# The second row's four down products of the FFN in two parts and three passes

### What does this kernel compute?

```python
xf = x.reshape(-1, x.shape[-1])
up = jnp.einsum('td,fd->tf', xf, W_up)
gate = jax.nn.silu(jnp.einsum('td,fd->tf', xf, W_gate))
h = gate * up
y = jnp.einsum('tf,df->td', h, W_down)
...
x = _layernorm(x + attn(x))
x = _layernorm(x + ffn(x))
```

### What does the change do?

ACT rounds each tile of row 1's gated values (`h_rounded`) and each tile of the down weights (`down_rounded`) to fp32r, and DVE makes the rests (`h_rest`, `down_rest`) in the place of the tiles themselves. The rounded parts lie in tiles that the Mamba part no longer uses. Both run during row 1's gate and up projections. Row 1's down products take three fp32r matmuls for each of the 11 tiles in place of one float32 matmul, and wait for each tile's rests by semaphores of their own. Row 0's down products stay as they were.

```diff
-        xc = sb("xc", [P, 2, CT, S])
-        sg = sb("sg", [P, 2, XT, S])
+        xc_lo, xc = sb_shared(("xc_lo", [P, 2, CT, S], F32R), ("xc", [P, 2, CT, S], F32))
+        sg_lo, sg = sb_shared(("sg_lo", [P, 2, XT, S], F32R), ("sg", [P, 2, XT, S], F32))
...
+        h_lo = [xc_lo[:, 0, t, :] for t in range(CT)] + [sg_lo[:, 0, 4, :]]
+        h_hi = [xc_lo[:, 1, t, :] for t in range(FT - XT, CT)] + [wo[:, 1, t, :] for t in range(FT - XT, XT - 1)]
+        down_lo = [sg_lo[:, 1, t, :] for t in range(XT)] + [xc_lo[:, 1, t, :] for t in range(FT - XT)]
+        down_hi = [wo[:, 0, t, :] for t in range(XT)] + [wo[:, 1, t, :] for t in range(FT - XT)]
...
@@ in block.scalar
-            evacuate([("f", FT + i, x) for i in range(FT) for x in range(2)])
+            def down_rounded(t):
+                r = ff_rows(t)
+                if t == 0:
+                    act.wait_ge(down_in, 16 * FT)
+                    act.wait_ge(out_mm, NS)
+                act.activation(down_hi[t][0:r, :], down_tiles[t][0:r, :], ACT.Copy).then_inc(fw_hi, 1)
+
+            def h_rounded(i):
+                r = ff_rows(i)
+                act.wait_ge(f_dve, FT + i + 1)
+                act.activation(h_hi[i][0:r, :], h_tiles[i][0:r, :], ACT.Copy).then_inc(fh_hi, 1)
+
+            for i in range(FT):
+                evacuate([("f", FT + i, 0)])
+                if i:
+                    h_rounded(i - 1)
+                down_rounded(i)
+                evacuate([("f", FT + i, 1)])
+            h_rounded(FT - 1)
...
@@ in block.vector
+            def h_rest(i):
+                r = ff_rows(i)
+                dve.wait_ge(fh_hi, i + 1)
+                dve.tensor_tensor(h_lo[i][0:r, :], h_tiles[i][0:r, :], h_hi[i][0:r, :].bitcast(F32), ALU.subtract
+                                  ).then_inc(fh_lo, 1)
+
+            def down_rest(t):
+                r = ff_rows(t)
+                dve.wait_ge(fw_hi, t + 1)
+                dve.wait_ge(f_down, CPB)
+                dve.tensor_tensor(down_lo[t][0:r, :], down_tiles[t][0:r, :], down_hi[t][0:r, :].bitcast(F32),
+                                  ALU.subtract).then_inc(fw_lo, 1)
+
             for i in range(FT):
+                if i:
+                    h_rest(i - 1)
+                    down_rest(i - 1)
                 evacuate([("f", FT + i, x) for x in range(2)])
                 if i < CPB:
                     dve.wait_ge(f_res, i + 1)
                     layernorms(LN2 + i)
+            down_rest(FT - 1)
+            h_rest(FT - 1)
...
@@ in block.tensor
+            def down_split(job):
+                c = job[1]
+                tok = slice(c % CPB * P, (c % CPB + 1) * P)
+                ring_free(job)
+                for t in range(FT):
+                    r = ff_rows(t)
+                    pe.wait_ge(fh_lo, t + 1)
+                    pe.wait_ge(fw_lo, t + 1)
+                    for x, v in ((h_hi, down_hi), (h_hi, down_lo), (h_lo, down_hi)):
+                        mm = pe.matmul(bank(job)[:, :], x[t][0:r, tok], v[t][0:r, :],
+                                       start=(t == 0 and v is down_hi and x is h_hi),
+                                       stop=(t == FT - 1 and x is h_lo))
+                mm.then_inc(f_down, 1)
...
@@ in run
-                    else:
+                    elif job[1] < CPB:
                         down(job)
+                    else:
+                        down_split(job)
```

More of the change, by code:

```diff
@@ L124, in build @@
         down_tiles = [sg[:, 1, t, :] for t in range(XT)] + [xc[:, 1, t, :] for t in range(FT - XT)]
+        h_lo = [xc_lo[:, 0, t, :] for t in range(CT)] + [sg_lo[:, 0, 4, :]]
+        h_hi = [xc_lo[:, 1, t, :] for t in range(FT - XT, CT)] + [wo[:, 1, t, :] for t in range(FT - XT, XT - 1)]
+        down_lo = [sg_lo[:, 1, t, :] for t in range(XT)] + [xc_lo[:, 1, t, :] for t in range(FT - XT)]
+        down_hi = [wo[:, 0, t, :] for t in range(XT)] + [wo[:, 1, t, :] for t in range(FT - XT)]
+        assert len(h_hi) == len(h_lo) == len(down_hi) == len(down_lo) == FT
         par_in = sem("par_in")
@@ L207, in build @@
         f_down = sem("f_down")
+        fh_hi = sem("fh_hi")
+        fh_lo = sem("fh_lo")
+        fw_hi = sem("fw_hi")
+        fw_lo = sem("fw_lo")
         f_res = sem("f_res")
@@ L1143, in run @@
                         x1_transposed(job)
+                    elif job[1] < CPB:
+                        down(job)
                     else:
-                        down(job)
+                        down_split(job)
             def project_out(n):
```

### What does the profiler show before the change?

One profiled execution on the slowest core, in us unless ns is written; L12 is line 12 of the kernel. 1 busy time (PEld: TensorE's weight loads), 2 busy tenths in 40 slices (PEclk: granted clock), 3 DMA queues, 4 the chain that ended last, 5 costly groups with the idle time before them and its releaser, 6 DMA issues. The chain is left out here.

```text
span 1794.6 us, 26841 instructions
## 1 busy us (share of the span) xinstructions
PE 1743.1 (97%) x10160; PEld 1387.2 (77%) x10160; DVE 1345.2 (75%) x1626; ACT 1122.4 (63%) x1468; POOL 889.1 (50%) x643
## 2 busy tenths in 40 slices
PE   8889999999999999999999999999999999899998
PEld 7668788887878787778888887878788878686583
DVE  5688887888888988788887888888888888664112
ACT  4766757576766667676758676676667676551120
POOL 3344555554554655355555455555655455543140
PEclk9999999999999999999999999999999999999999
DMA  5653535354534435344635353434534343633130
GB/s 167 199 147 94 171 106 175 106 163 115 153 101 144 137 116 164 117 141 129 209 106 172 102 163 96 160 113 121 166 115 147 115 149 104 177 86 104 30 91 24
DMA packets 167344, 233.00 MB, mean 130 GB/s; under 512 B 26320, under 2 KB 98640, under 8 KB 167216
## 3 DMA queue, kind: packets, MB, share of 16 engines
q1 hardware_dynamic: 167216, 231.28, 42.7%
HBM read 224.94 MB, written 6.29 MB: 129 GB/s over the span
## 5 line engine op out<-in xcount | busy, mean ns | idle before, releaser
L1111 PE MATMUL ring<-hid,w 128*128 128x512 f32 (+1 forms) x3984 | 964.5, 396 | 10.0 <-DVE hid L1037 2.9
L1111 PEld LDWEIGHTS ring<-hid,w 128*128 128x128 f32 (+1 forms) x3984 | 738.5, 188 | 182.7 <-issue 27.3
L521 POOL TENSOR_TENSOR w<-w_room,w 128x512 fp32r<-128x512 f32 (+1 forms) x332 | 425.1, 1288 | 464.7 <-ACT w L628 463.5
L796 DVE SCALAR_TENSOR_TENSOR cacc<-ring,cpar,cacc 128x511 f32<-128x511 f32 (+2 forms) x480 | 358.7, 748 | 220.7 <-ACT cacc L638 208.2
L638 ACT ACTIVATE cacc<-ring,cpar 128x512 f32<-128x512 f32 x160 | 123.9, 774 | 214.1 <-PE ring L1111 210.2
L628 ACT ACTIVATE w<-w_room 128x512 fp32r<-128x512 f32 (+1 forms) x332 | 203.8, 620 | 16.5 <-DMA w_room<-w_pieces 9.6
L706 ACT ACTIVATE E<-E 128x1024 f32<-128x1024 f32 x128 | 135.2, 1057 | 101.3 <-DVE E L879 100.7
L646 ACT ACTIVATE xc<-cacc 128x512 f32<-128x512 f32 x160 | 100.9, 631 | 117.3 <-DVE cacc L796 117.2
L879 DVE TENSOR_TENSOR E<-E,pM 128x1024 f32<-128x1024 f32 x128 | 155.3, 1213 | 5.4 <-DMA E<-cs_rows 3.9
L557 POOL TENSOR_TENSOR yhl<-y,yhl 128x1024 fp32r<-128x1024 f32 x64 | 153.6, 2400 | 0.0
L887 DVE TENSOR_TENSOR E<-E,pM 128x1024 f32<-128x1024 f32 x128 | 149.9, 1212 | 0.0
(11 more groups left out here) (103 smaller groups left out, 2058.6 us busy)
## 6 DMA issues: line engine op xcount, KB each, us to landing
w_room<-w_pieces SPq DMA_DIRECT2D x288, 256.0 KB, 3.0
E<-cs_rows SPq DMA_DIRECT2D x128, 512.0 KB, 4.8
wo_room<-w_out SPq DMA_DIRECT2D x64, 512.0 KB, 5.4
ecsb<-ecs_rows SPq DMA_DIRECT2D x96, 256.0 KB, 4.5
w_room<-ffn_gate SPq DMA_DIRECT2D x20, 256.0 KB, 3.2
w_room<-ffn_up SPq DMA_DIRECT2D x20, 256.0 KB, 3.2
acc<-hid_rows SPq DMA_DIRECT2D x8, 256.0 KB, 4.2
stat_rows<-wo_room SPq DMA_DIRECT2D x1, 2048.0 KB, 8.2
```

The source lines that it names most:

```text
L521: pool.tensor_tensor(w[:, k, 1, :, 0:r], w_room[:, k, 1, :, 0:r], w[:, k, 0, :, 0:r].bitcast(F32), ALU.subtract).then_inc(w_lo, 1)
L796: dve.scalar_tensor_tensor(out=o, in0=bank(job)[:, 0:S - d], scalar=cpar[:, u % 2, t, TAPS - 1 - d:TAPS - d], in1=o, op0=ALU.mult, op1=ALU ...
L1111: mm = pe.matmul(bank(job)[0:r, :], w[:, wslot(job), x, k, 0:r], hid[:, v, k, :], start=(i == 0), stop=(i == len(passes) - 1))
```

### How long did it take before?

| | |
|---|---|
| time, median of 3 runs | 1798.39 us (1795.75 to 1799.84) |
| profiled execution: its own time, its span | 1796.4 us, 1794.6 us |
| PE busy, share of the span | 1743.1 us, 97% |
| DVE, ACT, POOL busy | 1345.2, 1122.4, 889.1 us |
| granted TensorE clock, mean | 0.993 |

### What was expected?

TensorE was taken to bound the kernel's end; 8.1 us from the three passes and the 0.76 us wait were together 8.8 us less, giving 1789.5 us, from 1786 to 1793, with a 0.89 chance of faster.

### Did it help?

About level: a run takes 0.43% less time than it did.

| | before | after |
|---|---|---|
| median | 1797.02 us (1795.13 to 1799.84, 6 runs) | 1789.82 us (1788.36 to 1790.28, 6 runs) |
| ratio, 95% interval | | 0.9957 [0.9945, 0.9968] |
| profiled execution: time, span | 1796.4 us, 1794.6 us | 1789.35 us, 1787.5 us |
| PE, DVE, ACT, POOL busy | 1743.1, 1345.2, 1122.4, 889.1 us | 1736.0, 1371.6, 1134.2, 891.3 us |

The change makes the kernel faster by 0.43%; between the medians lie 7.2 us.

The account below looks back on a forecast made before the run.

Parts of the forecast that it names:

- 8.8 us forecast: Row 1's projections to the end of its down products: 8.1 us from the passes and the 0.76 us wait, together 8.8 us less.
- three passes take 30.0 us in place of 38.06: Row 1's down products: 132 fp32r matmuls at 227 ns, 30.0 us, replace 44 float32 matmuls at 865 ns, 38.06 us.
- the wait for the last gated tile would go: Before row 1's first down product: the 0.76 us wait for the last DVE product, with its two gaps, should go.
- The 8.1 us forecast for the passes: Row 1's down products on TensorE: three fp32r passes were to take 8.1 us less than the float32 matmuls.
- 6.8 us of other matmuls cover the last tile's copy and rest: Row 1's down products: 30 matmuls, 6.8 us, pass before the last tile is needed.
- copies and rests fit beside the projections: Beside row 1's projections (60 us): 22 ACT copies, 13.7 us, and 22 DVE subtractions, 15.2 us, leave both at about half.
- a DVE subtraction was put at 0.69 us: Beside row 1's projections: each of the 22 subtractions on DVE takes about 0.69 us, 15.2 us in all.
- DVE's load at about half: Beside row 1's projections: 15.2 us of new DVE work and the present 12.92 us, in 60 us, stay at about half.
- ACT stayed at about half: Beside row 1's projections: 13.7 us of new ACT copies and the present 16.24 us, in 60 us, stay at about half.
- the rounding of a weight piece for the projections was to move back by at most 1.2 us: Row 1's projections: rounding is delayed by at most two copies, 1.2 us, but runs two projections, 5.5 us, ahead of use.
- The rival of the prediction: Row 1's 22 projections each wait some 0.6 us for weight pieces: 13 us lost, about 1803 us; chance of slower 0.03.

### Why was the prediction right, and where steps of it were off?

**The main cause.** The gain is the down products' shorter time on TensorE, which bounds the kernel there: 44 float32 matmuls became 132 fp32r matmuls, and with the early start held the same (the split made, but used in one float32 matmul, against the changed kernel) the stretch from row 1's first projection to its last down product fell from 97.83 to 89.98 us, 7.85 us. Leaving out one of the three passes took off another 9.79 us and brought the median to 1780.83 us. The other part is that the first down product no longer waits for the last tile: alone it took 1.04 us off the stretch, and 0.96 us with the split made beside it. Together that is the 8.81 us between the two traces (98.79 and 89.98 us), against 8.8 us forecast.

**Each step.** That a float32 matmul of 512 columns costs 865 ns and an fp32r matmul with its weight load 227 ns, so that three passes take 30.0 us in place of 38.06, came out at 30.02 us. The Trainium skill, "FP8 and Floating Point Precision", section "TensorE Precision Notes", says that a true FP32 product takes four passes through the array, of the high and low parts with each other; this case's trace agrees, with two records 432 ns apart for each float32 matmul, together 3.8 times the 227 ns of one fp32r matmul. The change makes three of these four products itself.

That the wait for the last gated tile would go was right, and its size was a little small: 0.76 us was forecast, and about 1.0 us measured, because the row of 38.06 us held some 0.27 us of starting again after a standstill (37.79 and 37.80 us where PE ran on). The 8.1 us forecast for the passes are too large by about as much, so the sum held. That 6.8 us of other matmuls cover the last tile's copy and rest is shown by the run that waits for all tiles first: PE stood still for 2.19 us, and its down products took 0.25 us more.

That copies and rests fit beside the projections was right in its outcome (59.96 us with and without them), but two of its terms were wrong. The first: a DVE subtraction was put at 0.69 us, the time of the product that reads PSUM, and DVE's load at about half. The 22 rests took 26.6 us in place of 15.2, 1.2 us each, and DVE was busy for 38.22 of the 60 us. The rests read both operands from SBUF, and while POOL subtracts they run up to 1.78 us. ACT stayed at about half, as forecast (27.62 of 60 us).

The second: the rounding of a weight piece for the projections was to move back by at most 1.2 us, of a lead of 5.5 us over its use. It moved back by up to 3.3 us (one began 28.85 us after the projections' start in place of 25.56), by a path that the forecast did not have. The queue that loads these pieces also stores row 0's finished rows, in order; each store waits for the layernorm on DVE, which now comes after the rests, and the loads behind it wait too. The stores' wait in the kernel before (us in total, times, longest us):

```profile
SPq L502 <- DVE sg L951: 9.9, 4, 2.5
```

In the changed kernel, with ACT's wait for the loads, which the kernel before does not have:

```profile
SPq L513 <- DVE sg L981: 15.1, 4, 5.4
...
ACT w L639 <- DMA w_room<-ffn_up: 4.5, 3, 2.1
```

The tightest piece in the changed kernel: store, load, rounding on ACT, rest on POOL, and TensorE's first load of it (start us, us):

```profile
1714.99 0.34 SPq L513 DMA_DIRECT2D out<-sg  x1
1715.37 0.54 SPq L344 DMA_DIRECT2D w_room<-ffn_up  x1
...
1719.25 0.63 ACT L639 ACTIVATE w<-w_room 128x512 fp32r<-128x512 f32 x1 [2.14 <-DMA w_room<-ffn_up]
...
1719.96 1.36 POOL L532 TENSOR_TENSOR w<-w_room,w 128x512 fp32r<-128x512 f32 x1 [0.38 <-ACT w L639]
...
1721.53 0.19 PEld L1160 LDWEIGHTS ring<-hid,w 128*128 128x128 f32 x1
```

POOL's rest ended 0.2 us before TensorE loaded the piece; in the kernel before, the same piece was ready 2.5 us ahead (1717.25 and 1719.78 us). In the three other kernels that make the split, one weight load stood idle for 0.20 to 0.22 us, just behind a late DVE product that frees its PSUM bank, and the projections took 60.03 to 60.06 us. So the split fitted, with almost nothing to spare. No run moved the stores to another place, so that this order holds the loads back rests on these rows.

The rival of the prediction, that ACT and DVE hold back the weight pieces until each of the 22 projections waits some 0.6 us (about 1803 us), did not come: the pieces were held back, but short of TensorE. With the split made and not used, the kernel took 0.9991 [0.9981, 1.0001] of the kernel before, with projections of 60.04 us.

**7.2 and 8.8.** The medians differ by 7.2 us, the stretch by 8.81 us; the interval of the ratio, 0.9945 to 0.9968, is 5.8 to 9.9 us and holds both. The profiled execution of the changed kernel began row 1's projections 1.75 us later than that of the kernel before. Much of that was there at the start: the first projection of the whole kernel began at 16.40 us in place of 15.24, behind the first loads. The kernel before with the tile by tile wait alone, whose work is unchanged up to row 1's down products, began its first projection at 16.43 us and row 1's projections at 1694.34 us, later than either. So executions of the same work differ there by as much as 4.11 us; whether a small part of it belongs to the change was not settled.

### What carries over to other kernels?

Where a chain ends in float32 matmuls and the engines beside it have room, three fp32r passes for each cost 0.79 of the time (30.02 against 38.06 us), if the copies and rests can be made before PE needs them; price both from rows of the same kernel that show the distance from matmul to matmul, not a matmul's own duration. Give PE a wait for each tile and let the tile made last be used last: waiting for everything first would have given back some 2.4 of 8.81 us (2.19 of standstill and 0.25 after it). Ask what stands in order behind the work that the new work delays: here it was a store on the queue that also loads weights, and it left 0.2 us to spare. For a term under 1 us read the stretch in the chain of waits, since the whole time scatters by several us (1795.56 to 1803.17 us in 13 runs of the kernel before).

### What did the runs show of the hardware that was not expected?

A DVE subtraction of 128x512 with both operands in SBUF was lengthened while POOL was subtracting, and so was the layernorm's last step. DVE's product, which reads one operand from PSUM, was not, nor were the layernorm's statistics (L975), which read one SBUF tile. DVE's operations in order of time, changed kernel (start us, us, engine, line, out<-in):

```profile
1697.47 0.69 DVE L837 TENSOR_TENSOR xc<-ring,sg 128x512 f32<-128x512 f32 x1 [4.77 <-PE ring L1160]
1698.08 0.68 DVE L975 BATCH_NORM_STATS2 bst<-sg 128x6 f32<-128x512 f32 x1
...
1703.16 1.77 DVE L1105 TENSOR_TENSOR sg_lo<-sg,wo 128x512 fp32r<-128x512 f32 x1
...
1707.29 1.51 DVE L981 TENSOR_SCALAR sg<-sg,bag,ln_rstd 128x512 f32<-128x512 f32 x1 [0.94 <-POOL ln_rstd L584]
1708.71 1.78 DVE L1097 TENSOR_TENSOR xc_lo<-xc,xc_lo 128x512 fp32r<-128x512 f32 x1
1710.41 0.68 DVE L1105 TENSOR_TENSOR sg_lo<-sg,wo 128x512 fp32r<-128x512 f32 x1
...
1730.38 0.68 DVE L1105 TENSOR_TENSOR sg_lo<-sg,wo 128x512 fp32r<-128x512 f32 x1
```

and POOL's in the same stretch:

```profile
1695.94 2.55 POOL L532 TENSOR_TENSOR w<-w_room,w 128x512 fp32r<-128x512 f32 x2 [38.11 <-ACT w L639]
...
1702.95 1.44 POOL L532 TENSOR_TENSOR w<-w_room,w 128x512 fp32r<-128x512 f32 x1 [0.26 <-ACT w L639]
...
1707.22 2.73 POOL L532 TENSOR_TENSOR w<-w_room,w 128x512 fp32r<-128x512 f32 x2
...
1730.67 1.54 POOL L532 TENSOR_TENSOR w<-w_room,w 128x512 fp32r<-128x512 f32 x1 [0.76 <-ACT w L639]
```

The rest at 1710.41 us, when POOL had ended, took 0.68 us; those at 1703.16 and 1708.71 us, which ran beside POOL's subtractions, took 1.77 and 1.78 us. Of the 22 rests 14 were lengthened, and each of these ended 0.55 us after the POOL subtraction that was running when it began (1704.93 after 1704.39 us). The order of start counts: the rest at 1730.38 us began 0.29 us before POOL's subtraction and kept its 0.68 us, and POOL's took 1.54 us. The product at 1697.47 us lay wholly inside POOL's subtractions and took 0.69 us; the statistics at 1698.08 us lay more than half inside and took 0.68 us. Two of row 0's four last layernorm steps (L981, one SBUF tile as input) went from 0.55 to 1.51 and 1.52 us, and POOL's subtraction from 1290 to 1363 ns on average. In the kernel before, this step stood at 0.55 us all four times, since POOL's subtractions fell elsewhere. The Trainium skill, "SBUF — State Buffer", section "Who interferes with whom", says that DVE and GpSimd share a pair of SBUF ports, that a DVE instruction with two SBUF inputs or in a 2-port mode contends with a GpSimd instruction that reads SBUF, and that one of them then blocks; these rows agree, with 1.1 us added to a 0.68 us rest beside a POOL subtraction of 1.3 to 1.5 us. No run here took POOL's work away, so that this is the cause rests on the rows alone.
